# A Hough convolution with batch norm and a wavelet block on 8 cores: signals per bank, v's statistics shared out anew, and held loads

**Trace summary.** The page is one execution under the profiler, slowest core; times in us unless marked ns, Lnnn a source line. Parts: engine busy times, 40 slices in busy tenths (PEclk is TensorE's granted clock), DMA queues, the critical chain, the costliest instruction groups (busy, mean ns, idle before and its releaser), DMA issues.

```text
span 116.3 us, 2659 instructions; the slowest of 8 cores (113.8 to 116.3 us)
## 1 busy us (share of the span) xinstructions
PE 99.1 (85%) x1098; PEld 68.1 (59%) x1098; DVE 66.5 (57%) x152; ACT 51.4 (44%) x95; POOL 21.9 (19%) x54
## 2 busy tenths in 40 slices
PE   6869869998999989997499999999976889799800
PEld 4312348968499959833159999567622338687400
DVE  0006559978849636545899120794049997543780
ACT  0041185914471024592995010990044998832200
POOL 7600000003200000199000870001005910000000
PEclk9999999999999999999999999999999999999995
DMA  1999999999999999999950894000000000000005
GB/s 21 205 305 286 287 325 288 371 317 299 337 333 305 328 333 341 330 334 323 334 228 17 297 296 137 0 6 6 0 6 0 0 0 0 0 0 0 6 8 184
DMA packets 6655, 20.90 MB, mean 180 GB/s; under 512 B 1128, under 2 KB 1520, under 8 KB 6384
## 3 DMA queue, kind: packets, MB, share of 16 engines
q1 hardware_dynamic: 6064, 17.45, 46.6%
q0 software_dynamic: 432, 3.12, 8.3%
q10 hardware_dynamic: 144, 0.13, 0.3%
HBM read 20.17 MB, written 0.52 MB: 178 GB/s over the span
## 4 chain that ended last, share of the span: by engine, by line
PE 63%; DMA 9%; issue 8%; ACT 7%; DVE 6%; SPq 3%; DVEq 1%
PE psum L638 17%; PE psum L720 11%; PE psum L626 11%; DMA raw<-votec 9%; PE psum L580 9%; ACT devs L1028 3%; PE psum L795 2%; PE psum L558 2%; PE psum L591 2%; PE psum L549 2%; PE psum L827 1%; PE psum L840 1%; PE psum L603 1%; DVE X L1303 1%; SPq L416 1%
## 5 line engine op out<-in xcount | busy, mean ns | idle before, releaser
L626 PE MATMUL psum<-ht,w_rho_r 128*128 128x360 f32 (+1 forms) x72 | 13.3, 336 | 1.0 <-ACT ht L904 1.0
L626 PEld LDWEIGHTS psum<-ht,w_rho_r 128*128 128x128 f32 x72 | 11.9, 188 | 3.2 <-ACT ht L904 2.3
L720 PE MATMUL psum<-tiles,zT 128*128 128x288 f32 (+9 forms) x84 | 13.0, 314 | 0.0
L720 PEld LDWEIGHTS psum<-tiles,zT 128*128 128x128 f32 x84 | 12.0, 189 | 1.5 <-issue 0.8
L638 PE MATMUL psum<-pad,w 32*32 32x512 f32 x288 | 11.3, 598 | 1.5 <-issue 1.5
L580 PE MATMUL psum<-ring,rT 128*128 128x160 f32 (+7 forms) x96 | 11.9, 278 | 0.3 <-ACT rT L904 0.3
L580 PEld LDWEIGHTS psum<-ring,rT 128*128 128x128 f32 x96 | 11.1, 192 | 0.6 <-ACT rT L904 0.5
L1028 ACT ACTIVATE devs<-X,small 128x1024 f32<-128x1024 f32 x8 | 9.2, 1153 | 2.3 <-DVE small L1308 2.3
L1303 DVE SCALAR_TENSOR_TENSOR X<-psum,vec,X 128x1024 f32<-128x1024 f32 x8 | 9.8, 1279 | 0.6 <-PE psum L770 0.6
L638 PE MATMUL psum<-pad_i,w 32*32 32x512 f32 x288 | 10.1, 596 | 0.0
L549 PE MATMUL psum<-X,wto 128*32 128x512 f32 x32 | 8.4, 597 | 1.6 <-DMA X<-x 1.6
(11 more groups left out here) (171 smaller groups left out, 153.5 us busy)
## 6 DMA issues: line engine op xcount, KB each, us to landing
X<-x SPq DMA_DIRECT2D x7, 512.0 KB, 14.3
early_piece<-rest SPq DMA_DIRECT2D x4, 512.0 KB, 13.7
piece_raw<-rest SPq DMA_DIRECT2D x4, 512.0 KB, 10.1
piece_votes<-rest SPq DMA_DIRECT2D x4, 512.0 KB, 14.6
piece_z<-rest SPq DMA_DIRECT2D x3, 512.0 KB, 5.6
tiles<-votet POOLq DMA_DIRECT2D x1, 1084.0 KB, 13.6
tiles<-votet POOLq DMA_DIRECT2D x1, 1082.0 KB, 16.2
tiles<-votet POOLq DMA_DIRECT2D x1, 880.0 KB, 9.4
```

The costliest lines, as they stand in the source:

```text
L626: mm = nc.tensor.matmul(o[:, :, c0:c0 + CSEG + pads], w_rho_r[:, wl, s, :], ht4[:, hl, b, :, CZ - CSEG - pads:CZ], start=(first and s == 0 ...
L720: return nc.tensor.matmul(bank[NR * g + r][:, :].rearrange("p (y x) -> p y x", x=WW)[:, y0:y1, x0:x1], zT[:, g, c, l, w, :, :].rearrange(" ...
```

**Old kernel.**

| what | value |
|---|---|
| time, median of 3 runs | 117.19 us (116.76 to 119.57) |
| the profiled execution: its time, its span | 118.08 us, 116.3 us |
| spans of the 8 cores | 113.8 to 116.3 us |
| busy, of the span: TensorE matmul, VectorE, ScalarE, GpSimd | 85%, 57%, 44%, 19% |
| granted TensorE clock, mean of the slowest core | 0.986 |
| chain that ended last: TensorE, DMA, issue, ScalarE, VectorE | 63%, 9%, 8%, 7%, 6% |
| DMA traffic between 20 and 50 us | 328 to 334 GB/s, engines fully busy |

**Computes.**

```python
y    = conv1x1(x, W_to, b_to)                          # 128 -> 32 channels
ht   = einsum('bcp,pq->bcq', relu(y), vote) / total    # Hough transform
z    = relu(batchnorm(conv_9x1(ht, W_filt) + b_filt))
iht  = einsum('bcq,pq->bcp', relu(z), vote) / 32       # and back
h2   = conv3x3(concat([y, iht]), W_cat) + b_cat        # 64 -> 32 channels
v    = x + conv1x1(h2, W_from, b_from)                 # 32 -> 128 channels
out0 = batchnorm(v)                                    # over images and pixels
# wavelet block on out0: Haar transform, 1x1 fusion + norm + relu, spatial gate,
# channel gate, 1x1 projection + norm + relu, added to the input, inverse Haar
```

**Modification.** In v's stage, `h2_ps` is signalled for each bank; ScalarE evicts three banks, VectorE one. The first image is added and squared in halves, and the pivot comes from its first half. Image 6 is added by TensorE (identity times x, into the banks of its projection), and VectorE takes its statistics with `bn_stats`; sums are then weighted, and GpSimd squares the mean terms. The taps on y are shared out 1, 2, 3 and 3 in place of 2, 1, 1+3 and 2. Loads of pieces 7 to 12 are asked for once z's affine factors are ready. A third of `rho_conv(3)` goes behind `spread(1)`. Of the four bias matmuls near the end one goes behind the hidden layer, in place of one warming matmul.

```diff
-Y_FIRST, Y_STATS, Y_LAST, Y_BACK = 2, (1, 1), 3, 2
+Y_FIRST, Y_STATS, Y_BACK = 1, (2, 3), 3
...
+V_SUMMED, V_ADDED = ((0, 0), (0, 1), (1, None), (2, None), (3, None), (4, None), (5, None), (7, None)), 6
+VS_PARTS, VS_BIAS, VS_PIVOT, NVS = len(V_SUMMED), len(V_SUMMED) + 4, len(V_SUMMED) + 8, len(V_SUMMED) + 9
...
+        def far_means(engine, ops, run):
+            engine.wait_ge(sem("vshift"), due("vshift", 1, run))
+            ops.tensor_tensor(small[:, 23:24], small[:, 20:21], vec[:, V_BFROM:V_BFROM + 1], ALU.add).then_inc(sem("vfar_b"), 1)
+            engine.wait_ge(sem("vfar_b"), due("vfar_b", 1, run))
+            engine.wait_ge(sem("vbn"), due("vbn", 2, run))
+            ops.tensor_scalar(far[:, :], vst[:, VS_PARTS:VS_PARTS + 4, 1], small[:, 23:24], 16.0, ALU.add, ALU.mult) \
+                .then_inc(sem("vfar"), 1)
+            engine.wait_ge(sem("vfar"), due("vfar", 1, run))
+            ops.tensor_tensor(vst[:, VS_BIAS:VS_BIAS + 4, 2], far[:, :], far[:, :], ALU.mult).then_inc(sem("vfar"), 1)
...
             sp.wait_ge(sem("rT_ps"), 2 * G)
             load_piece(first)
-            sp.wait_ge(sem("hough_ps"), G * NCH)
+            sp.wait_ge(sem("zaff"), 1)
             for i in range(first + 1, first + 1 + VOTE_SLOTS):
                 load_piece(i)
-            sp.wait_ge(sem("ht_norm"), G * NCH)
             load_piece(first + 1 + VOTE_SLOTS)
             load_piece(first + 2 + VOTE_SLOTS)
...
             halve_v(pool, pool, 0)
+            far_means(pool, pool, 0)
...
-            def conv_step(part, image, tap):
+            def conv_step(part, image, tap, done=None):
...
-                return mm
+                    if done and q == NQT - 1:
+                        mm.then_inc(sem(done), 1)
...
-            rho_conv(3)
+            rho_conv(3, terms=((0, 0), (1, 0)))
             spread(1)
+            rho_conv(3, terms=((0, 1),))
...
                 conv_y(Y_STATS[n])
-            conv_y(Y_LAST)
...
             for tap in range(9):
-                mm = conv_step(1, pad_i, tap)
-            mm.then_inc(sem("h2_ps"), 1)
+                conv_step(1, pad_i, tap, done="h2_ps" if tap == 8 else None)
...
+                pe.wait_ge(sem("v_sb"), due("v_sb", 4, run))
+                for h in range(2):
+                    nc.tensor.matmul(bank[4 + h][:, :], ident[:, :], v_of(V_ADDED)[:, 512 * h:512 * h + 512],
+                                     start=True, stop=False, skip_group_check=True)
+                pe.wait_ge(sem("v_sb"), due("v_sb", 5, run))
+                project_from(3, added=(0, 1))
...
-                for k in range(4):
+                def bias(k):
                     nc.tensor.matmul(bank[(5 + k) % 8][:, 0:NP2], diag_b[:, k, :], ones[:, 0:1].to_broadcast([128, NP2]),
                                      start=True, stop=False)
+                for k in BAND_ORDER[:3]:
+                    bias(k)
                 pe.wait_ge(sem("pooled"), due("pooled", 1, run))
                 nc.tensor.matmul(bank[2][0:8, 256:258], w1t[:, :], pool2[:, :], start=True, stop=True).then_inc(sem("hid_ps"), 1)
-                keep_clock(WARM_L1[0], bank[3][:, :], rT[:, 0, 0, 0, :], rT[:, 0, 0:2, :, :].rearrange("p k g m -> p (k g m)"))
+                bias(BAND_ORDER[3])
...
             def tail(run):
                 h2_act(0, run)
-                h2_act(2, run)
+                h2_act(1, run)
+                h2_act(3, run)
                 act.wait_ge(sem("vshift"), due("vshift", 1, run))
-                for i in range(B):
-                    act.wait_ge(sem("v_sb"), due("v_sb", i + 1, run))
-                    if i >= 2:
-                        act.wait_ge(sem("vsq"), due("vsq", i - 1, run))
-                    nc.scalar.activation(devs[:, i % 2, :], v_of(i), ACT.Square,
-                                         bias=small[:, 20:21], accum_out=vsq[:, i:i + 1]).then_inc(sem("vsq"), 1)
+                for n, (i, half) in enumerate(V_SUMMED):
+                    act.wait_ge(sem("v_sb"), due("v_sb", n + 1, run))
+                    if n >= 2:
+                        act.wait_ge(sem("vsq"), due("vsq", n - 1, run))
+                    nc.scalar.activation(part_of(devs[:, n % 2, :], half), part_of(v_of(i), half), ACT.Square,
+                                         bias=small[:, 20:21], accum_out=vst[:, n, 2:3]).then_inc(sem("vsq"), 1)
...
             def tail(run):
-                h2_dve(1, run)
-                h2_dve(3, run)
+                h2_dve(2, run)
...
-                for i in range(B):
-                    v = v_of(i).rearrange("p (h n) -> p h n", h=2)
+                for n, (i, half) in enumerate(V_SUMMED):
+                    v = part_of(v_of(i), half)
                     o = 4 * (i // 2 % 2) + 2 * (i % 2)
+                    of = psum[:, o:o + 2, :] if half is None else bank[o + half]
                     dve.wait_ge(sem("yy_ps"), due("yy_ps", i // 2 + 1, run))
-                    V.scalar_tensor_tensor(v, psum[:, o:o + 2, :], vec[:, V_BFROM:V_BFROM + 1], v,
-                                           ALU.add, ALU.add, accum_out=vsum[:, i:i + 1]).then_inc(sem("v_sb"), 1)
+                    V.scalar_tensor_tensor(v, of, vec[:, V_BFROM:V_BFROM + 1], v,
+                                           ALU.add, ALU.add, accum_out=vst[:, n, 1:2]).then_inc(sem("v_sb"), 1)
...
+                for h in range(2):
+                    k = VS_PARTS + 2 * h
+                    V.bn_stats(vst[:, k:k + 2, :].rearrange("p a s -> p (a s)"), bank[4 + h][:, :]).then_inc(sem("vbn"), 1)
...
-                link(V.tensor_reduce(small[:, 11:12], vsum[:, :], AX.X, ALU.add))
+                link(V.tensor_tensor_reduce(out=vws[:, :], in0=vst[:, :, 1], in1=vw[:, :], scale=1.0, scalar=0.0, op0=ALU.mult,
+                                            op1=ALU.add, accum_out=small[:, 11:12]))
                 link(V.tensor_scalar(small[:, 12:13], small[:, 11:12], 1.0 / nv, small[:, 20:21], ALU.mult, ALU.add))
-                link(V.scalar_tensor_tensor(vsq[:, B:B + 1], small[:, 12:13], -nv, small[:, 12:13], ALU.mult, ALU.mult))
-                link(V.tensor_scalar(small[:, 18:19], small[:, 11:12], -1.0 / nv, None, ALU.mult))
-                dve.wait_ge(sem("vsq"), due("vsq", B, run))
+                link(V.scalar_tensor_tensor(vst[:, VS_PIVOT, 2:3], small[:, 12:13], -nv, small[:, 12:13], ALU.mult, ALU.mult))
+                dve.wait_ge(sem("vsq"), due("vsq", len(V_SUMMED), run))
+                dve.wait_ge(sem("vfar"), due("vfar", 2, run))
...
-                link(V.tensor_reduce(small[:, 15:16], vsq[:, :], AX.X, ALU.add))
+                link(V.tensor_reduce(small[:, 15:16], vst[:, :, 2], AX.X, ALU.add))
                 V.tensor_scalar(small[:, 13:14], small[:, 15:16], 1.0 / nv, 0.0, ALU.mult, ALU.max).then_inc(sem("vvar_ok"), 1)
+                link(V.tensor_scalar(small[:, 18:19], small[:, 11:12], -1.0 / nv, None, ALU.mult))
```

More of the change, by code:

```diff
@@ L145 @@
 BEYOND = B * (NRHO - RB * NOUT) * NTH / RB
-WARM_START, WARM_SPREAD, WARM_V, WARM_NORM, WARM_L1 = 4, 2, 3, 6, (1, 2)
+WARM_START, WARM_SPREAD, WARM_V, WARM_NORM, WARM_L1 = 4, 2, 3, 6, 2
 CUT_ROWS = 12
@@ L166 @@
 NLOOK = NCH + len(ACT_LOOKS) + len(DVE_LOOKS)
-Y_FIRST, Y_STATS, Y_LAST, Y_BACK = 2, (1, 1), 3, 2
-assert Y_FIRST + sum(Y_STATS) + Y_LAST + Y_BACK == 9
-TAIL = {"h2_ps": 1, "h2_act": 2, "h2_dve": 2, "yy_ps": 4, "v_sb": 8, "vshift": 1, "vsq": 8, "vvar_ok": 1,
+Y_FIRST, Y_STATS, Y_BACK = 1, (2, 3), 3
+assert Y_FIRST + sum(Y_STATS) + Y_BACK == 9
+TAIL = {"h2_ps": 4, "h2_act": 3, "h2_dve": 1, "yy_ps": 4, "v_sb": 8, "vshift": 1, "vsq": 8, "vfar_b": 1, "vbn": 2, "vfar": 2, "vvar_ok": 1,
         "vstd": 1, "fus_s": 2, "xaff": 1, "shift_ps": 1, "fused_b": 1, "fused_ps": 2,
@@ L284, in hough_haar_program @@
         rec = new("rec", [128, NCH, CROWS // 32])
-        vsum = new("vsum", [128, B])
-        vsq = new("vsq", [128, B + 1])
+        vst = new("vst", [128, NVS, 3])
+        vw = new("vw", [128, NVS])
+        vws = new("vws", [128, NVS])
+        far = new("far", [128, 4])
         rest = new("rest", [128, NLOOK])
@@ L395, in synthesis, with part_of @@
                                   half_rows(mix[:, 2:4, c0:c1]), op).then_inc(sem(f"res_{name}"), 1)
+        def part_of(image, half):
+            return image.rearrange("p (h n) -> p h n", h=2) if half is None else image[:, 512 * half:512 * half + 512]
         def halve_v(engine, ops, run):
-            engine.wait_ge(sem("v_sb"), due("v_sb", 1, run))
+            engine.wait_ge(sem("v_sb"), due("v_sb", 2, run))
             v = corners(X[:, OWN, :])
@@ L491, in _ @@
             pool.memset(zw[:, B, 1:2], 0.0)
+            pool.memset(vw[:, 0:VS_PARTS], 1.0)
+            pool.memset(vw[:, VS_PARTS:VS_BIAS], 256.0)
+            pool.memset(vw[:, VS_BIAS:VS_BIAS + 1], float(NPIX))
+            pool.memset(vw[:, VS_BIAS + 1:NVS], 0.0)
+            pool.memset(vst[:, VS_BIAS + 1:NVS, 1], 0.0)
             pool.memset(z[:, :, :, :, WQ:32], 0.0)
@@ L751, in _ @@
```

(55 more changed lines are left out.)

**Effect.** New time over old: 0.974, so faster.

| | before | after |
|---|---|---|
| time, median | 117.28 us (4 runs, 116.76 to 119.57) | 114.06 us (4 runs, 113.82 to 114.18) |
| ratio of the times | | 0.974, 95% interval 0.969 to 0.979 |
| profiled execution: time, span of the slowest core | 118.08 us, 116.3 us | 114.16 us, 112.4 us |
| spans of the 8 cores | 113.8 to 116.3 us | 110.4 to 112.4 us |
| busy: TensorE matmul, VectorE | 99.1 us, 66.5 us | 100.0 us, 66.2 us |

The account below looks back on a forecast made before the run. TensorE bounds from the z stage to the second convolution's end, then VectorE's additions to the end of v's statistics. Terms of 0.5, 0.6, 1.0, 0.8, 0.3 and 0.1 us sum to 3.3 us: 113.8 us, range 112.3 to 115.6.

Parts of the forecast that it names:

- Part of a product of the z stage (`rho_conv(3)`) moved to fill the wait for ScalarE's `ht`: Last third of `rho_conv(3)` moves behind `spread(1)` and fills the 0.5 us TensorE waits for ScalarE's `ht`: 0.5 us.
- Held loads: Behind the second aggregation four taps lose 1.06 us, taken for late instructions; holding loads should clear most of it: 1.0 us.
- Taps shared out anew: One tap, not two, ahead of the first aggregation and two behind it close the second aggregation's 0.69 us wait: 0.6 us.
- A signal per bank: Image pair 0's bank is done before the last tap, so ScalarE's first eviction (0.70 us) hides under the convolution: 0.8 us.
- v's stage: First addition to reduction of squares, 11.27 us: `bn_stats` replace an addition, image 6's square goes, small operations unhide: 0.3 us.
- The bias behind the hidden layer: The bias moved behind the hidden layer: 0.1 us.
- The feared stall of the taps near 69 us: Held loads saturate DMA until about 72 us; taps beginning near 69 us stall 3.5 us or more, ending at 117.5 us.

**Why the prediction was right in sum, and where two of its terms were off.**

The change took 3.2 us off (117.28 to 114.06 us), and the main cause is that TensorE no longer stands still where its path is the kernel's path. The largest part comes from the held loads: bulk loads that nobody needs yet are asked for later. Behind the second aggregation of z's statistics TensorE ran dry 49 matmuls into a stretch of taps, 1.1 us on a typical core and up to 2.4 us on the slowest, since a block of its instructions came late while the loads kept the DMA engines full (295 to 336 GB/s). With the wait for the loads moved and nothing else, the kernel before went to 0.985 of its time (0.981 to 0.988), 1.8 us; with the whole change but this wait it stayed about 1.15 us above the changed kernel. The second part is the signal per bank, by which the first bank of the convolution is evicted while the last tap still runs: with one signal for all four banks put back, 0.9 us returned.

By steps of the prediction:

- **Part of a product of the z stage (`rho_conv(3)`) moved to fill the wait for ScalarE's `ht`, 0.5 us.** Right, by the traces before and after; no run took it out alone. From the start of that product to the first tap a core took 9.25 us before and 8.77 after; TensorE's 0.51 us wait for `ht` is gone.
- **Held loads, 1.0 us, since TensorE's instructions come late while the DMA engines are full.** The mechanism holds, the size was too small: 1.8 us alone in the kernel before, and about 1.15 us in the changed kernel, which the intervals do not tell apart. The prediction took one core's 1.06 us for the size and cut it. The gap differs from core to core, and the metric is the slowest of 8: in the kernel before, holding the loads took 1.13 us off the median core and also 0.66 us off the distance between it and the slowest. The late block is rarer with the loads held, and not gone: it still cost 0.3 to 0.65 us on three of eight cores of the kernel before with its loads held, and up to 0.8 us on two of eight when the changed kernel was repeated. The Trainium skill, "Runtime: NRT & Kernel Launch", section "Instruction fetch mechanics", says that each engine's instructions come in blocks over a DMA queue of its own and that the cost of a block boundary is mostly hidden. The trace agrees on the block (a packet marked "instruction" that starts 2.2 to 2.8 us ahead of each resumption) and not on the cost: 1.1 us on a typical core, and 2.4 us on one, were not hidden.
- **Taps shared out anew, 0.6 us, by closing a 0.69 us wait at the second aggregation.** This step failed. The wait did close, but with three taps behind the aggregation and not four TensorE came to the back projection before `zT` was there, and waited 0.44 us on it. With only the old shares put back the kernel took 114.06 us, the same, and the median path from the first tap to the projection was 33.81 us against 33.68: 0.13 us. The prediction closed a wait and did not ask what the next product waits for. In the kernel before the first part of `zT` ended 3.79 us behind the second aggregation, while the aggregation and three taps take 3.7 us: a wait of about 0.1 us could be foreseen (an estimate from these two numbers). The other 0.3 us could not: a small VectorE multiplication on the way to `zT` took 0.47 us with the new shares and 0.16 us with the old, on every core of every trace. With the new shares it starts about 0.15 us behind the start of a GpSimd operation of 1.48 us, with the old about 0.8 us; whether that is the cause was not tested.
- **A signal per bank, 0.8 us.** Right: with one signal put back 0.9 us of the time and 0.99 us on the path returned, with 0.89 us of idle time ahead of the projection.
- **v's stage (the additions and squares for the last batch norm), 0.3 us.** Right, by both of its sides: 11.27 to 11.00 us. The image added by TensorE with its statistics from two `bn_stats` (1.29 us for both) gains 0.41 us, as one square of 1.15 us less is waited for; the first image in halves costs 0.14 us, as the stretch of 11.41 us shows when VectorE adds that image again. 0.95 us of small operations stands between the last `bn_stats` and the reduction of the squares, which before ran in the shadow of a square.
- **The bias behind the hidden layer, 0.1 us.** It is there: from the first fused product to the last projection 8.06 us became 7.98. It is given back: the way from the reduction to the fused product takes 1.46 us, not 1.38. The added time stands between the end of ScalarE's square root and VectorE's reciprocal (0.11 us after, 0.03 before on the slowest cores). One small VectorE operation was moved ahead of the reciprocal, but it had ended 0.37 us before it, so why it takes longer stays open.
- **The feared stall of the taps near 69 us did not come.** On the slowest core the DMA engines moved 270 to 381 GB/s in each microsecond from 60 to 73 us, yet the 12 taps on y and on `pad_i` from 69.47 us on run in 12.85 us, 1.07 us each, without a gap.

The sum, 3.3 us, leads from 117.19 to 113.9 us, not quite to the 113.8 that was forecast. That it lay so near the 3.2 us measured was in part luck. The taps were put 0.5 us too high, and the loads 0.15 to 0.8 us too low. The effects also overlap: the held loads alone gave 1.8 us and everything else without them 1.9 us, 3.7 us together, where the whole change gave 3.1 us by the ratio of the times.

**What to carry to other kernels.**

An idle stretch of an engine marked "issue", at the same instruction on every core, is worth a look at the DMA queues: look for a packet of instructions shortly ahead and for bulk loads around it, and hold loads that nobody waits for yet. Where the metric is the slowest of several cores, such a gap counts with its worst core, not its typical one. A closed wait is worth only what the next wait on the same path leaves: follow the path to the next operand that another engine makes, and read afterwards whether the small operations on that way still take as long as they did.

**What the runs showed of the hardware that was not expected.**

- The gap behind a late block of instructions is not bound to full DMA engines at the very moment. With the loads held, core 4 of the kernel before still had a pause of 0.52 us in its weight loads, up to 54.58 us, while the DMA share was 0.05 to 0.14 since 52 us; its packet started at about 52.30 us, 0.1 us ahead of the second aggregation, where on four other cores it started 1.1 to 2.0 us ahead. Why it started so late with few loads in the queue was not tested.
- From the start of such a packet to the first weight load behind the gap it is 2.2 to 2.8 us (31 cores). The packet itself, 16 KB, takes a good part of it: 1.54 us on core 3 of the kernel before and 0.98 us on core 5 of the changed kernel without the held loads (12.3% of 16 engines over 0.5 us).
- The same VectorE multiplication of two 128x1 vectors took 0.16 us on 24 cores and 0.45 to 0.49 us on 40 others. The difference seen in the traces is how soon it starts behind a GpSimd operation (0.8 against 0.15 us); the cause was not tested.
- 16 small matmuls (32x32 weights, 512 columns, fp32) overlap so well that each of the 32 records of a tap adds 36 ns (1.14 us for 32), though the mean of one is 598 ns.
